# Order of small transfers, a gating product and a weight block in an adaLN transformer layer

## What was changed

In SyncE's loop the two rows of maxima of the next pair now come first, then the bias table of that pair, then the spreading of the parts, then the weights of the pair five on. On GpSimd the low part of FFN block 1 is made one iteration earlier, behind block 0. On VectorE the gating of the output weights of the last two pairs now stands behind the first two bands of the last pair.

```diff
@@ SyncE
             for it in range(PAIRS):
                 if it < LAST:
+                    max_rows_in(it + 1)
                     biases_in(sp, it + 1)
+                if it + 2 < PAIRS:
+                    spread(it + 2)
                 if it + 5 < PAIRS:
                     load_pair(it + 5)
-                if it < LAST:
-                    max_rows_in(it + 1)
-                if it + 2 < PAIRS:
-                    spread(it + 2)
@@ GpSimd
                 if it == LAST - 2:
                     ffn_weights_lo(0)
+                    ffn_weights_lo(1)
                 if it == LAST - 1:
-                    ffn_weights_lo(1)
                     ffn_weights_lo(2)
@@ VectorE
             scaled_context(LAST - 1, 0)
+            last_band(0, 0, 0)
+            last_band(0, 0, 1)
             gate_out_weights()
-            for kt in (0, 1, 2):
-                last_band(0, 0, kt)
+            last_band(0, 0, 2)
             last_lower_part(0, 0)
```

## The program it belongs to

```python
sa, ca, ga, sb, cb, gb = (mod[:, i] for i in range(6))   # from silu(c) @ wmod; ga, gb kept away from 0
h = layernorm(x) * (1 + ca) + sa
x = x + ga * attention(h)      # 16 heads of 64, S = 512, T5 relative position bias, softmax, @ Wo
h = layernorm(x) * (1 + cb) + sb
x = x + gb * ffn(h)            # two routed experts (top 1 of 2) and a shared one, hidden 512, relu
# attention: scores = q @ k^T ; softmax(scores + rel_emb[bucket(k - q)]) @ v
```

## Baseline

| | before |
|---|---|
| median of 3 runs | 140.82 us (140.04 to 154.92) |
| profiled execution, its own time | 141.19 us |
| its span, slowest core | 139.4 us (cores 137.7 to 139.4) |
| granted TensorE clock, every core | 1.0 |
| TensorE busy | 129.7 us (93%) |
| VectorE busy | 111.3 us (80%) |
| GpSimd busy | 88.9 us (64%) |
| ScalarE busy | 86.6 us (62%) |

### Its profile

One profiled execution on the slowest core, in us unless ns is written; L12 is line 12 of the kernel. 1 busy time (PEld: TensorE's weight loads), 2 busy tenths in 40 slices (PEclk: granted clock), 3 DMA queues, 4 the chain that ended last, 5 costly groups with the idle time before them and its releaser, 6 DMA issues.

```text
span 139.4 us, 4128 instructions; the slowest of 8 cores (137.7 to 139.4 us)
## 1 busy us (share of the span) xinstructions
PE 129.7 (93%) x1480; PEld 79.4 (57%) x1480; DVE 111.3 (80%) x256; ACT 86.6 (62%) x268; POOL 88.9 (64%) x116
## 2 busy tenths in 40 slices
PE   6998987979999999999999999999979989999990
PEld 2253342437466547356546654754748768799990
DVE  0847976997989998998998999898466478887772
ACT  4226365875766768477666865896837563677750
POOL 1416025797589869588968976997999964053110
PEclk9999999999999999999999999999999999999999
DMA  4994799977754785793692388289200000000011
GB/s 110 240 192 136 194 165 209 220 153 168 98 120 110 154 140 113 173 134 52 135 221 41 83 163 152 51 186 203 38 0 5 5 0 0 5 2 2 7 38 38
DMA packets 11925, 14.82 MB, mean 106 GB/s; under 512 B 1472, under 2 KB 8032, under 8 KB 11904
## 3 DMA queue, kind: packets, MB, share of 16 engines
q1 hardware_dynamic: 11616, 14.33, 50.5%
q10 hardware_dynamic: 288, 0.23, 0.8%
HBM read 7.69 MB, written 0.55 MB: 59 GB/s over the span
## 4 chain that ended last, share of the span: by engine, by line
PE 72%; DVE 10%; DMA 6%; ACT 4%; issue 3%; SPq 1%; POOL 1%; DVEq 0%; ACTq 0%; POOLq 0%
PE twin L1388 7%; PE twin L1399 7%; PE twin L1254 5%; PE twin L1432 5%; PE twin L1433 4%; PE twin L1434 4%; PE twin L1370 4%; DMA exp_bias<-bias_scratch 4%; PE twin L1504 2%; PE twin L1299 2%; PE twin L1707 2%; PE twin L1498 2%; DMA far_scratch<-far_stage 2%; PE twin L1682 2%; PE twin L1704 2%
## 5 line engine op out<-in xcount | busy, mean ns | idle before, releaser
L584 POOL TENSOR_TENSOR probs_lo<-probs 128x512 f16<-128x512 f32 x55 | 56.8, 1047 | 15.6 <-DVE probs L1022 14.1
L1012 DVE TENSOR_REDUCE row_max<-twin 128x2 f32<-128x1024 f32 x28 | 34.0, 1218 | 1.0 <-PE twin L1370 1.0
L733 ACT ACTIVATE probs<-twin 128x294 f32<-128x294 f32 (+2 forms) x84 | 22.6, 308 | 13.9 <-PE twin L1399 13.7
L1022 DVE TENSOR_TENSOR probs<-twin,exp_bias 128x218 f32<-128x218 f32 (+1 forms) x56 | 23.5, 427 | 7.0 <-ACT twin L735 5.8
L1432 PE MATMUL twin<-v_hi,probs 128*128 128x65 f16 x224 | 23.1, 194 | 0.0
L1433 PE MATMUL twin<-v_lo,probs 128*128 128x64 f16 x224 | 23.1, 193 | 0.0
L1434 PE MATMUL twin<-v_hi,probs_lo 128*128 128x65 f16 x224 | 23.0, 193 | 0.0
L1432 PEld LDWEIGHTS twin<-v_hi,probs 128*128 128x128 bf16 x224 | 20.6, 97 | 4.0 <-issue 1.8
L1388 PE MATMUL twin<-op_a 128*128 128x512 f16 x56 | 21.2, 379 | 1.7 <-DVE probs L1022 1.0
L735 ACT ACTIVATE twin<-twin 128x218 f32<-128x218 f32 (+1 forms) x56 | 22.1, 395 | 0.0
L1433 PEld LDWEIGHTS twin<-v_lo,probs 128*128 128x128 bf16 x224 | 20.5, 99 | 2.2
(11 more groups left out here) (177 smaller groups left out, 312.5 us busy)
## 6 DMA issues: line engine op xcount, KB each, us to landing
op_a<-parts SPq DMA_DIRECT2D x32, 128.0 KB, 2.5
w_raw<-in_w SPq DMA_DIRECT2D x13, 256.0 KB, 4.4
exp_bias<-bias_scratch SPq DMA_DIRECT2D x8, 308.0 KB, 5.7
op_b<-parts SPq DMA_DIRECT2D x16, 128.0 KB, 2.4
x<-in_x SPq DMA_DIRECT2D x1, 256.0 KB, 3.2
w_raw<-in_w SPq DMA_DIRECT2D x2, 128.0 KB, 5.3
op_b<-const_keyrows SPq DMA_DIRECT2D x1, 256.0 KB, 7.4
wmod<-in_wmod SPq DMA_DIRECT2D x1, 256.0 KB, 6.9
```

Source lines behind the costliest of these rows:

```text
L584: pool.tensor_tensor(probs_lo[:, o:o + S], probs[:, o:o + S], probs[:, o:o + S].bitcast(BF16)[:, 1:2 * S:2], ALU.subtract).then_inc(lo_poo ...
L733: outside = act.activation(probs[:, o + a:o + b], st_bank(kt)[:, a:b], ACT.Exp)
L1012: dve.reduce_max(row_max[:, t:t + TPB + 1:TPB], s_twin(n, t)[:, :].rearrange("p (h c) -> p h c", c=S), AXX).then_inc(top_done, 2)
L1022: dve.tensor_tensor(probs[:, o + q0:o + q1], st_bank(kt)[:, q0:q1], exp_bias[:, g2 - c0:g2 - c0 - (q1 - q0):-1], ALU.mult).then_inc(band_d ...
```

## A guess before measuring

TensorE, busy 93% of the span in a ring with ScalarE and VectorE, was taken as the bound. Table waits of 5 x 1.2 + 0.7 + 1.5 = 8.2 us, gating saving up to 0.4, net about +8: 148.6 us, range 143.8 to 151.5.

## On the chip

New time over old: 1.0141, so slower.

| | before | after |
|---|---|---|
| median | 140.54 us (4 runs, 140.04 to 154.92) | 142.50 us (4 runs, 141.76 to 142.66) |
| ratio | 1 | 1.0141, 95% interval 1.0085 to 1.0198 |
| profiled execution, its own time | 141.19 us | 142.66 us |
| span of the slowest core | 139.4 us (core 7) | 140.9 us (core 3) |
| spans of the eight cores | 137.7 to 139.4 us | 137.1 to 140.9 us |

The kernel became slower by 1.4%, 2.0 us; the forecast was 8 us slower. Ratios are taken from fast executions alone, which the one of 154.92 us is not, so they can differ a little from the ratio of the medians beside them.

What follows compares the result with a forecast made beforehand.

Steps and rivals of the forecast that it cites:

- That the table would come late: SyncE's line: pair 6's table, issued behind the rows at 88.67, lands at about 94.4; its first band ran at 92.79.
- the delay would add up: Pair loop: the delay comes back each iteration, because the next maxima, and so the next table, are behind these bands.
- A table takes 5.2 to 7.0 us from issue to landing, median 5.7: Bias table transfers: landing time taken from the kernel before, used to place pair 6's landing at 94.4, at best 93.9.
- a lateness of 1.6 us in each pair: VectorE's first band of pair 6: a new wait of 1.6 us for the table.
- I count 1.2 us for each of pairs 2 to 6: Pairs 2 to 6: VectorE's new wait of 1.6 us, less an estimated 0.4 us that TensorE fills with other work.
- The cost of pair 1: Pair 1: the table behind the rows of maxima costs about 0.7 us.
- That of pair 7: Pair 7: the table would land at 104.7, 2 us behind the band at 102.69; counted as 1.5 us.
- The prediction's own way to no loss: Tables without a pair's weights behind them land in 4 us, bands never wait, gating's 0.4 us is left: 140.4 us.
- The gating of the output weights: VectorE, last pair: 0.41 us ahead of two bands that TensorE waited for; moving it saves up to 0.4 us.
- The FFN block, a cost of up to 1 us on the gates: GpSimd: 1.17 us moved ahead of pair 5's lower parts and the gates; up to 1 us, falling into the new waits.

## Afterwards

### Why the prediction missed the size

The forecast was 148.6 us, and 143.8 us at the least; the kernel took 142.50 us (140.54 before).

The main cause of the measured 1.4% is the place of the bias table in SyncE's line. A table is what VectorE needs for the first band of a pair of heads; the two rows of maxima are what TensorE needs for its scores, and SyncE has to wait until they are made. Before, the table was issued 3.7 to 6.5 us ahead of the maxima of its pair, and SyncE then mostly stood idle; after, it stands behind them, and on the slowest core it lands 0.2 to 1.2 us after VectorE wants it, in five of the seven pairs. With the table issued a pair ahead and all else of the change kept, the kernel took 140.50 us, no different from before (ratio 0.9985, 0.9955 to 1.0015); with SyncE's order alone it took 143.79 us (ratio 1.0272). DMA: Bandwidth & Descriptors of the Trainium skill ("Rules for kernel authors") has it as a rule: issue the DMA early, wait on its semaphore late. Both runs agree.

Point by point:

- That the table would come late, that VectorE would wait for it, and that the delay would add up because the next maxima lie behind these bands: right. Issued at 90.59 it landed at 95.03 for pair 6, and from pair 3 to pair 7 the maxima ran 0.50, 0.76, 1.14, 1.89 and 2.29 us behind.
- "A table takes 5.2 to 7.0 us from issue to landing, median 5.7", and so a lateness of 1.6 us in each pair: this is the first term that failed. The 5.7 us came from tables that were issued right behind other loads or spreads. In the changed kernel the maxima go out after some microseconds in which SyncE issued nothing, and the table right behind them landed in 4.4 to 5.4 us in pairs 2 to 6 on the slowest core, and in 3.6 in pair 7. That what stands ahead of it in the queue counts is shown: with a 256 KB block put ahead of it again the landings rose by 0.7 us in the mean.
- "I count 1.2 us for each of pairs 2 to 6", 6.0 in all: this is the term that was mis-sized most. Measured were 0.50, 0.26, 0.38, 0.75 and 0.40, together 2.29 us. Beside the landing, the time from maxima to first band, which is the deadline of the table, was taken from pair 6 alone (5.4 us). It is 5.4 in pairs 2, 4, 5 and 6, but 6.5 in pair 3, where VectorE first computes the gates, and 6.8 in pair 1. And part of a wait is absorbed: 0.95 us in pair 2 delayed the next maxima by 0.50. For one, VectorE had waited 0.23 us for ScalarE later in that pair, and that wait is gone.
- The cost of pair 1, forecast as 0.7 us: nothing, since its first band comes 6.8 us behind the maxima, and the table, issued 1.3 us behind them, landed in 4.8. That of pair 7, forecast as 1.5 us: nothing, since the table landed 3.6 us after its issue, just as VectorE came to the band. These two terms were 2.2 of the 8.2 us.
- The prediction's own way to no loss, tables that land in 4 us and bands that never wait, was close to what happened on half of the cores. On cores 0, 2, 4 and 6 the median landing was 3.8 to 4.1 us, and their loop took 0.4 to 0.7 us longer than before, against 2.2 to 2.4 us on the others. The reason that it gave, a pair's weights no longer behind the table, is not what made the landing short in the later pairs: there no such weights were left to load before either, and the tables took 5.2 to 5.9 us.
- The gating of the output weights, moved behind two bands, a gain of up to 0.4 us: right in place, but not by itself. Alone it gave nothing (140.45 against 140.67 us, ratio 0.9993), because TensorE then waited 0.63 us for the low parts that GpSimd makes. With the FFN block gone from ahead of those, both moves together gave 0.6 us in the last pair (7.51 against 8.15 us from maxima to x).
- The FFN block, a cost of up to 1 us on the gates that falls into the new waits: right. It is there, as a wait of ScalarE of 1.07 us for `b2g`, a product that GpSimd now makes later. With SyncE's order as before it delayed the maxima of pair 7 by 0.36 us, and the two moves together gained 0.3% (140.13 us, ratio 0.9972). With the new order it cost nothing there: from the maxima of pair 6 to those of pair 7 it is 10.67 us with and 10.68 us without the two moves.

What stays open: by the medians the two moves are worth 0.5 us on the old order of SyncE and 1.3 us on the new one (143.79 to 142.50 us). The traces show 0.3 us for the one and 0.6 us for the other, since the FFN block's cost falls away there, and don't account for the rest.

### What to carry to other kernels

A queue that stands idle before a wait is a free place for whatever is needed next: put behind the wait, a prefetch becomes a part of the loop's period. To size such a move, take the landing time from a transfer that meets the queues as the moved one will, and the deadline from every iteration, not from one; and look at all cores, since the slowest one sets the metric. When a move takes an operation out of a wait, look at the next wait behind it (here GpSimd's low parts) before counting the gain.

### What the runs showed of the hardware

The same table of 308 KB landed in 3.2 to 7.5 us from issue over these runs, sooner where SyncE had issued nothing for some microseconds (on the slowest core a median of 5.0 us in the changed kernel against 5.7 before). Cores 1, 3, 5 and 7 were slower at it than 0, 2, 4 and 6 in the changed kernel (medians 4.8 to 5.0 against 3.8 to 4.1 us), and again with SyncE's order alone (4.6 to 4.9 against 3.9 to 4.3) and with the table a pair ahead (4.8 to 5.1 against 4.2 to 4.7); in the kernel before the two groups don't separate (5.2 to 5.8 against 5.5 to 5.8). No run here says why. The table of pair 7, with no spread or load issued behind it, landed in 3.2 to 3.6 us on all eight cores of the changed kernel, odd and even alike. After a wait of TensorE of 2.58 us the granted clock was 0.52 and 0.63 in the next two stretches of 4 us, so that such a wait costs more than itself; it also fell behind one of 1.94 us, and stayed at full behind one of 2.43 us.
